# Cross-attention and mixture of experts on eight cores: shared expert first, twelve experts for all tokens at once, a new order

**Profiler page.** The page is one execution under the profiler, slowest core; times in us unless marked ns, Lnnn a source line. Parts: engine busy times, 40 slices in busy tenths (PEclk is TensorE's granted clock), DMA queues, the critical chain, the costliest instruction groups (busy, mean ns, idle before and its releaser), DMA issues.

```text
span 150.9 us, 3051 instructions; the slowest of 8 cores (148.2 to 150.9 us)
## 1 busy us (share of the span) xinstructions
PE 130.1 (86%) x1079; PEld 115.1 (76%) x1079; DVE 114.8 (76%) x290; ACT 64.6 (43%) x153; POOL 76.5 (51%) x104
## 2 busy tenths in 40 slices
PE   6778982995898939999996779799998999999992
PEld 2235651584898839989885678799998999999991
DVE  3318798899999878669999999897269538539982
ACT  3103871731767181543666452434055223333530
POOL 4505855287399148477856847620096114325420
PEclk9999996599999975899999999999999999999999
DMA  2898787916336898497403200000614400002002
GB/s 69 167 204 275 255 230 144 265 42 208 106 112 133 211 359 142 94 196 163 177 0 93 66 4 0 0 4 7 211 67 139 168 13 0 0 4 72 0 0 70
DMA packets 8915, 16.86 MB, mean 112 GB/s; under 512 B 1250, under 2 KB 4804, under 8 KB 8900
## 3 DMA queue, kind: packets, MB, share of 16 engines
q1 hardware_dynamic: 8900, 16.67, 42.4%
HBM read 16.11 MB, written 0.56 MB: 110 GB/s over the span
## 4 chain that ended last, share of the span: by engine, by line
DVE 38%; PE 33%; issue 12%; DMA 9%; SPq 3%; ACT 2%; POOL 1%; DVEq 0%; ACTq 0%; POOLq 0%
DVE h_lo L788 7%; DVE wgu_lo L315 7%; PE ffn_ps L841 6%; PE ffn_ps L842 5%; PE ffn_ps L843 5%; DMA raw<-in_weights 5%; DVE act L771 4%; DMA k_block<-in_keys 4%; PE att_ps L841 3%; PE att_ps L843 3%; PE att_ps L842 3%; DVE act L775 3%; SPq L333 3%; DVE scores L668 2%; DVE x_norm L707 2%
## 5 line engine op out<-in xcount | busy, mean ns | idle before, releaser
L841 PE MATMUL ffn_ps<-x2t_hi,w_hi 128*128 128x256 f32 x172 | 49.4, 287 | 3.8 <-DVE act L775 2.3
L842 PE MATMUL ffn_ps<-x2t_lo,w_hi 128*128 128x256 f32 x172 | 48.0, 279 | 0.0
L843 PE MATMUL ffn_ps<-x2t_hi,wgu_lo 128*128 128x256 f32 x172 | 47.9, 278 | 0.0
L490 POOL TENSOR_TENSOR act<-act,spread 128x256 f32<-128x256 f32 x32 | 25.3, 798 | 35.2 <-DVE act L775 20.7
L788 DVE TENSOR_TENSOR h_lo<-act,h_hi 128x256 fp32r<-128x256 f32 (+2 forms) x45 | 26.0, 605 | 14.0 <-ACT h_hi L609 13.8
L841 PEld LDWEIGHTS ffn_ps<-x2t_hi,w_hi 128*128 128x128 f32 x172 | 32.7, 190 | 4.8 <-issue 2.4
L842 PEld LDWEIGHTS ffn_ps<-x2t_lo,w_hi 128*128 128x128 f32 x172 | 32.6, 190 | 0.0
L843 PEld LDWEIGHTS ffn_ps<-x2t_hi,wgu_lo 128*128 128x128 f32 x172 | 32.5, 189 | 0.0
L609 ACT ACTIVATE h_hi<-act 128x256 fp32r<-128x256 f32 (+2 forms) x45 | 17.9, 409 | 25.9 <-POOL act L490 23.9
L597 ACT ACTIVATE act<-ffn_ps 128x256 f32<-128x256 f32 (+1 forms) x44 | 16.4, 379 | 23.9 <-PE ffn_ps L843 19.0
L771 DVE SCALAR_TENSOR_TENSOR act<-act,ffn_ps 128x256 f32<-128x256 f32 (+2 forms) x45 | 18.2, 405 | 5.2 <-ACT act L597 4.9
(11 more groups left out here) (113 smaller groups left out, 206.4 us busy)
## 6 DMA issues: line engine op xcount, KB each, us to landing
raw<-in_weights SPq DMA_DIRECT2D x21, 384.0 KB, 5.7
spread<-combine_rows SPq DMA_DIRECT2D x7, 512.0 KB, 5.4
k_block<-in_keys SPq DMA_DIRECT2D x16, 128.0 KB, 4.8
v_raw<-in_values SPq DMA_DIRECT2D x4, 264.0 KB, 7.1
resid<-in_x SPq DMA_DIRECT2D x4, 128.0 KB, 6.1
out<-resid SPq DMA_DIRECT2D x4, 128.0 KB, 1.8
spread_sh<-combine_rows SPq DMA_DIRECT2D x2, 128.0 KB, 7.2
raw<-in_last_gate_up SPq DMA_DIRECT2D x1, 128.0 KB, 2.1
```

Of the source, the lines that this page charges most:

```text
L490: nc.gpsimd.tensor_tensor(act[0:rows, n % HIDDEN, :], act[0:rows, n % HIDDEN, :], weight, ALU.mult).then_inc(weighted, 1)
L841: nc.tensor.matmul(out_ap, a_hi, b_hi, start=first, stop=False, skip_group_check=True)
L842: nc.tensor.matmul(out_ap, a_hi, b_lo, start=False, stop=False, skip_group_check=True)
L843: return nc.tensor.matmul(out_ap, a_lo, b_hi, start=False, stop=last, skip_group_check=True)
```

**Old kernel.**

| what | value |
|---|---|
| time, median of 3 runs | 151.71 us (151.03 to 153.22) |
| the profiled execution: time, span of its slowest core | 152.57 us, 150.9 us |
| spans of the 8 cores | 148.2 to 150.9 us |
| busy: TensorE, VectorE, GpSimd, ScalarE | 86%, 76%, 51%, 43% |
| chain that ended last: VectorE, TensorE, issue, DMA | 38%, 33%, 12%, 9% |
| DMA, all queues | 16.86 MB |

**Reference program.**

```python
def mha(q, k, v):                      # 16 heads of 16, q = layernorm(x), k = v = ctx; 64 sequences of 64
    scores = einsum('bhqd,bhkd->bhqk', qh, kh) / 4
    scores = where(causal, scores, -10000.0)
    return einsum('bhqk,bhkd->bhqd', softmax(scores), vh)

def ffn(x):                            # width 256; 16 experts of 128, top 4; shared expert of 704
    probs = softmax(x @ w_router)
    topk_w, topk_ids = top_k(probs, 4);  topk_w /= sum(topk_w)
    combine = sum(one_hot(topk_ids) * topk_w)          # tokens x 16
    act = silu(x @ w_gate[e]) * (x @ w_up[e]) * combine[:, e]
    moe = sum over e of act @ w_down[e]
    shared = (silu(x @ w_sh_gate) * (x @ w_sh_up)) @ w_sh_down
    return moe + sigmoid(x @ w_sh_expert_gate) * shared

x = x + tanh(g_xattn) * mha(layernorm(x), ctx, ctx)
x = x + tanh(g_ffn) * ffn(layernorm(x))                # everything float32
```

**Patch.** The 22 chunks are renumbered: shared slices 0 to 5, then the 16 experts. Steps are now 32: ten chunks (shared, four experts) for group 0, twelve experts for both groups at once (512 columns), then the four experts and the shared slices for group 1. Shared steps are not multiplied by a gate on GpSimd; their sums are, once, when they are added to the residual. Weights of the twelve experts share a ring of five places. The key blocks of pairs 0 and 1 are made on the chip from the values (copy, transposes, masked copies). Layer-norm centring moves partly to ScalarE, the routing has fewer operations, its weights for the first experts come from memory and not by products, and every engine's list is new.

```diff
+ONCE = SHARED_CHUNKS + QUAD
+RESIDENT, WRING = ONCE, 5
+FIRST, BOTH = ONCE, CHUNKS - ONCE
+STEPS = [(c, (0,)) for c in range(ONCE)] + [(c, (0, 1)) for c in range(ONCE, CHUNKS)] + \
+    [(c, (1,)) for c in range(SHARED_CHUNKS, ONCE)] + [(c, (1,)) for c in range(SHARED_CHUNKS)]
 ORDER = {
     "PE":
...
+        "queries:0 keys:0 score:0 queries:1 keys:1 score:1 turn0:0 turn1:0 value0:0 value1:0 turn0:1 turn1:1 "
+        "value0:1 value1:1 queries:2 project:0 score:2 route:0 project:1 gate_up:0 weigh:0 route:1 gate_up:1 "
+        "gate_up:2 weigh:1 turn0:2 turn1:2 value0:2 value1:2 gate_up:3 queries:3 down:0 score:3 gate_up:4 "
+        "project:2 gate_up:5 gate_up:6 route:2 gate_up:7 turn0:3 gate_up:8 weigh:2 turn1:3 value0:3 value1:3 "
+        "down:1 down:2 gate_up:9 project:3 down:3 down:4 route:3 gate_up:10 weigh:3 down:5 gate_up:11 down:6 "
...
-LO_ON_POOL = (6, 15, 18)
+LO_ON_POOL = (3, 7)
+HIDDEN_LO_ON_POOL = (2, 4, 5)
+MADE_KEYS = (0, 1)
+CENTER_ON_ACT = (2, 3)
...
-            for p in range(2):
-                load_x(p)
-            for p in range(2):
-                load_keys(p)
+            load_x(0)
+            load_values(0)
+            load_x(1)
+            load_values(1)
...
+            def flatten(p):          # ScalarE
+                sc.wait_ge(values_loaded[p % 2], 16)
+                nc.scalar.activation(
+                    v_flat[:, p, :, :, :].rearrange("p b k (j c) -> p b (k j) c", j=QUARTERS),
+                    v_raw[:, p % 2, :, 0:4 * HD].rearrange("p j (b c) -> p b j c", b=2),
+                    ACT.Copy).then_inc(values_flat, 1)
+            def keys(p):             # ScalarE; VectorE does the other half likewise
+                for u in range(2):
+                    last = nc.scalar.activation(k_block[:, p % 2, 0, :, 2 * SEQ * u:2 * SEQ * (u + 1)],
+                                                banks(p)["keys"][0], ACT.Copy, scale=key_side[:, u:u + 1])
...
+            def center2(p):          # ScalarE, was VectorE
+                nc.scalar.activation(x2_norm[:, :], resid[:, p, :], ACT.Identity,
+                                     bias=shift2[:, p:p + 1], scale=rstd2[:, p:p + 1]).then_inc(x2_normed, 1)
...
             def gate_up(n):
+                if n == FIRST:
+                    te.wait_ge(x2t_lo_made, PAIRS)
...
             def choose(p):
-                nc.vector.tensor_copy(top_k[:, 0:TOP_K], top8[:, 0:TOP_K]).then_inc(route_step, 1)
-                nc.vector.tensor_scalar(exponent[:, 0:EXPERTS], logits[:, 0:EXPERTS], top8[:, 0:1],
-                                        None, ALU.subtract).then_inc(route_step, 1)
+                nc.vector.tensor_scalar(less_top[:, :], top8[:, 0:1], -1.0, None, ALU.mult).then_inc(top_made, 1)
+                nc.vector.memset(top8[:, TOP_K:], FAR).then_inc(top_made, 1)
...
+            def add_sums(k):
...
                     nc.vector.scalar_tensor_tensor(
+                        out=resid[:, pair, :], in0=sums_ps[sums_of(n)[g]][p],
+                        scalar=shared_gate[:, pair:pair + 1] if shared else half_tanh[:, 0:1],
+                        in1=resid[:, pair, :], op0=ALU.mult, op1=ALU.add).then_inc(sums_added, 1)
```

More of the change, by code:

```diff
@@ L48, with is_shared, weighted_count, hidden_lo_count @@
     "PE":
[12 rows of a table removed]
[10 rows of a table added]
     "SP":
[4 rows of a table removed]
[4 rows of a table added]
     "Pool":
[9 rows of a table removed]
-    "ACT":
[12 rows of a table removed]
-    "DVE":
[13 rows of a table removed]
-}
-LO_ON_POOL = (6, 15, 18)
-WARM = {"start": 9, "queries": (2, 0), "score": (0, 1), "turn1": (0, 1), "value1": (0, 0),
[7 rows of a table added]
+    "ACT":
[12 rows of a table added]
+    "DVE":
[12 rows of a table added]
+}
+LO_ON_POOL = (3, 7)
+HIDDEN_LO_ON_POOL = (2, 4, 5)
+MADE_KEYS = (0, 1)
+CENTER_ON_ACT = (2, 3)
+WARM = {"start": 9, "keys": (0, 0), "queries": (2, 0), "score": (0, 1), "turn1": (0, 1), "value1": (0, 0),
         "turn0": (3, 2), "project": (0, 5)}
 def done(n, p=GROUP_PAIRS - 1):
-    return n + 1 if n < TAIL else TAIL + GROUP_PAIRS * (n - TAIL) + p + 1
+    return n + 1 if n < TAIL else TAIL + p + 1
+def is_shared(n):
+    return STEPS[n][0] < SHARED_CHUNKS
+def weighted_count(n):
+    return sum(not is_shared(m) for m in range(n + 1))
+def hidden_lo_count(n, p=GROUP_PAIRS - 1):
+    same = sum((m in HIDDEN_LO_ON_POOL) == (n in HIDDEN_LO_ON_POOL) for m in range(n))
+    return same + (1 if n < TAIL else p + 1)
+def home(n):
+    if n < FIRST:
+        return (n % 3,), n % UNITS
+    if n < FIRST + BOTH:
+        k = n - FIRST
+        return (2 * k % 6, (2 * k + 1) % 6), (2 * k) % UNITS
+    k = n - FIRST - BOTH
+    return (k % 5,), k % UNITS
+def units(n):
+    return set(range(home(n)[1], home(n)[1] + len(STEPS[n][1])))
+def before_in_banks(n):
+    return max([m for m in range(n) if set(home(m)[0]) & set(home(n)[0])], default=-1)
+def before_in_units(n):
+    return max([m for m in range(n) if units(m) & units(n)], default=-1)
+def weight_home(c):
+    return c if c < RESIDENT else RESIDENT + (c - RESIDENT) % WRING
+def spread_use(n):
+    c, groups = STEPS[n]
+    quad = (c - SHARED_CHUNKS) // QUAD
+    return SPREADS - 1 if quad == 0 and groups == (1,) else quad
 def lo_count(i):
     return sum((j in LO_ON_POOL) == (i in LO_ON_POOL) for j in range(i + 1))
+def sums_of(n):
+    return {g: 2 if g == 1 and is_shared(n) else g for g in STEPS[n][1]}
 def in_order(engine):
@@ new lines, in flamingo_block @@
+        x2t_lo = sb("x2t_lo", [128, KC, TOKENS], f32r)
+        spread = sb("spread", [128, 2, QUAD, TOKENS])
+        act = sb("act", [128, UNITS * GROUP])
+        h_hi = sb("h_hi", [128, UNITS * GROUP], f32r)
+        h_lo = sb("h_lo", [128, UNITS * GROUP], f32r)
+        att_ps = ps("att_ps", [128, 4, 512])
+        ffn_ps = ps("ffn_ps", [128, 4, 512])
+        ring = [ffn_ps[:, b, :] for b in range(3)] + [att_ps[:, b, :] for b in range(3)]
+        sums_ps = [[bank[:, p * D:(p + 1) * D] for p in range(GROUP_PAIRS)]
+                   for bank in (ffn_ps[:, 3, :], att_ps[:, 3, :])]
@@ new lines, in flamingo_block, with gate_and_up, hidden @@
+        sums_ps.append([ffn_ps[:, 3, 0:D], ring[5][:, 0:D]])
+        def gate_and_up(n):
+            b, rows = home(n)[0], hidden_rows(STEPS[n][0])
+            if len(b) == 2:
+                return ring[b[0]][0:rows, :], ring[b[1]][0:rows, :]
+            if STEPS[n][0] == SHARED_CHUNKS - 1:
+                return ring[b[0]][0:rows, 0:GROUP], ring[b[0]][rows:2 * rows, 0:GROUP]
+            return ring[b[0]][0:rows, 0:GROUP], ring[b[0]][0:rows, GROUP:]
+        def hidden(buffer, n, where=None):
+            first, rows = home(n)[1] * GROUP, hidden_rows(STEPS[n][0])
+            where = where or slice(0, len(STEPS[n][1]) * GROUP)
+            return buffer[0:rows, first + where.start:first + where.stop]
@@ L326, in load_keys @@
             def load_keys(p):
-                after(sp, valued[1], p - 1)
+                after(sp, scored[0], p - 1)
+                after(sp, scored[1], p - 1)
                 for q in range(2):
@@ L373, in load_spread_sh, with load_spread @@
-            def load_spread_sh(g):
-                after(sp, weighted, CHUNKS * g)
-                sp.dma_start(spread_sh[:, :], combine_dram[g, EXPERTS:COMBINE, :].broadcast_to([128, GROUP]))\
-                    .then_inc(spread_sh_loaded, 16)
+            def load_spread(q):
+                where = {0: slice(0, GROUP), SPREADS - 1: slice(GROUP, TOKENS)}.get(q, slice(0, TOKENS))
+                quad, width = q % QUADS, where.stop - where.start
+                sp.wait_ge(combine_stored, 16 if q == 0 else 16 * GROUPS)
+                if q >= 2:
+                    sp.wait_ge(weighted, weighted_count(max(n for n in range(TAIL) if not is_shared(n)
+                                                            and spread_use(n) == q - 2)))
+                rows = combine_dram[quad * QUAD:(quad + 1) * QUAD, where]
+                sp.dma_start(spread[:, q % 2, :, 0:width],
+                             rows.unsqueeze(0).broadcast_to([128, QUAD, width]))\
+                    .then_inc(spread_loaded[q % 2], 16)
@@ L527, in _ @@
                     hidden_in(n)
+                if step == "lo" and n in HIDDEN_LO_ON_POOL:
+                    hidden_lo(n)
         @block.scalar
         def _(sc):
+            def flatten(p):
[5 more added lines that the diff above has]
+            def keys(p):
+                sc.wait_ge(sides_made, QUARTERS)
+                sc.wait_ge(keys_turned, 2 * p + 1)
+                for u in range(2):
+                    last = nc.scalar.activation(k_block[:, p % 2, 0, :, 2 * SEQ * u:2 * SEQ * (u + 1)],
+                                                banks(p)["keys"][0], ACT.Copy, scale=key_side[:, u:u + 1])
+                last.then_inc(keys_made[0], 1)
             def query_copy(p):
@@ L546, in turned @@
             def turned(p, half):
+                after(sc, valued[half], p - 1)
```

(171 more changed lines are left out.)

320 lines of the change are left out of this document (132 added, 188 removed), and 90 rows, old and new, of the table ORDER.

**Predicted.** The prediction took VectorE to bound the time up to pair 3's routing, about 65 us, and TensorE the 77.6 us behind it: 142.6 us, slightly less with half the weight loads. It forecast 142 us, 136 to 148.

**Outcome.** New time over old: 0.9505, so faster.

The changed kernel takes 144.49 us (median of 4 runs, 144.41 to 144.51) where the kernel before takes 152.47 us in the same comparison (151.03 to 153.43): a ratio of 0.9505, 95% interval 0.9392 to 0.9618. It is faster, by 7 to 8 us. The profiled execution took 144.41 us; the spans of its cores are 139.1 to 142.7 us.

What follows compares the result with a forecast made beforehand.

Steps and rivals of the forecast that it cites:

- TensorE bounds the end: FFN behind pair 3's routing: 636 products of 256 columns at 117 ns, 74.6 us, with VectorE not limiting there.
- The front gives 3 us: Start of the kernel: about 3 us given back, with 1 MB of key blocks less to load and two short copies more.
- The last routing comes at 65 us: Routing of pair 3: VectorE has 38 us of work after 26 us, hence 64 us, about 65 with gaps.
- the third part: VectorE before pair 3's routing: about 16.5 us for pairs 2 and 3, and 5 us left of pairs 0 and 1.
- Behind the routing there are 77.6 us: After pair 3's routing: 74.6 us of products without attention between, plus about 3 us for last hidden step, sums and store.
- Wide steps are slightly faster: 512-token FFN steps: half the weight loads make the time slightly less, 142 us in place of 142.6.
- The strongest way to 155 us: Pair 3's small dependent operations do not shorten, VectorE's queue being full; routing 3 at 78 us, TensorE starves, time 155 us.
- The sum itself, 65 + 77.6 us: Whole kernel: routing of pair 3 at 65 us plus 77.6 us behind it gives 142.6 us.

**Why the prediction came out as it did.**

The change made the kernel faster, from 152.5 to 144.5 us (ratio 0.9505), where 142 us was forecast with a range of 136 to 148. The main cause: TensorE gets through the attention and the start of the FFN with 12.6 us less time spent on anything but FFN products. Up to the last routing product (the last pair's tokens with the router) that time is 41.7 us where it was 54.3 (median over the cores, FFN products counted at 117 ns each). Of the 12.6 us, 7.0 are time in which TensorE was idle (18.8 us before, 11.8 after); the rest are other products and a granted clock of 0.97 up to there where it was 0.92. Behind that product TensorE runs almost without a gap in both kernels, but for one wait in the changed one, with which 4 us of the gain are lost again.

- *TensorE bounds the end, at 117 ns for 256 columns, and all products keep that price.* Right. From 74 us on TensorE is busy for all of the time until the last product. With the wait described below removed, the span from the last routing product on is 78.3 us; 77.6 was forecast.
- *The front gives 3 us, as 1 MB of keys is not loaded.* Right in kind and size: the first FFN product comes 3.4 us earlier, and with the keys loaded again the kernel took 147.6 us, 3.1 more.
- *The last routing comes at 65 us, set by VectorE's 38 us of work from 26 us on.* The mechanism is borne out in part, and the term was mis-sized: the routing comes at 58.6 us, and VectorE is busy for only 29.1 of the 32.5 us until then. By its groups on core 0 (30.2 us there), the ten gates and their hidden rests took 9.6 us for 10 and the weights' rests 5.4 for 6.5; what was too large is the third part, all other operations of the pairs, 15.2 us for 21.5. The subtractions are shorter than in the rows used (from 24 to 74 us a hidden rest took 432 ns for 731, a weights' rest 796 for 937), but that is 1.5 us here. Why the small operations came out a third smaller was not looked into. With VectorE's former work put back it is busy for 32.2 of 35.7 us and the routing comes at 61.6 us, where kernels with the relieved VectorE have it at 58.6 to 60.2: it moves with VectorE's work. Waits set it as well: when GpSimd again multiplied the shared steps and waited for the routing, the routing came 2.9 us later and the kernel took 144.5 to 146.4 us against 139.1 to 140.3; with five places for hidden values in place of eight it took 143.4 to 144.8 us (all of these with the wait of the next point removed). The prediction named neither of the two.
- *Behind the routing there are 77.6 us.* This step failed: it is 82.4 us (median). The forecast had only sums of busy time there. In the event a 16-column operation of VectorE in the routing of the last pair, 0.17 us when free, took 3.5 us on every core, until GpSimd had ended five operations without a gap. Both of its inputs are in SBUF. TensorE idled for 2.7 us behind it, and on five of the eight cores its clock was then 0.79 to 0.82 over eight microseconds. One wait that keeps GpSimd back until this operation is done (on core 0 by 0.29 us) gave 139.1 and 140.3 us, 4 to 5 us less than the changed kernel. The Trainium skill, page "SBUF — State Buffer", section "Who interferes with whom", says that a VectorE instruction with two SBUF inputs contends with a GpSimd instruction that reads SBUF, and calls the port pair that the two engines share an exclusive lock; by that rule, the trace agrees on the block, and here it spans a whole row of GpSimd's operations and not one.
- *Wide steps are slightly faster for the halved weight loads.* Hardly: TensorE takes 233 ns for 512 columns, twice 117. With all wide operations as halves the kernel took 146.0 us, 1.5 more; in the stretch where the two differ it is 1.3 us.
- *The strongest way to 155 us, a chain of pair 3 that does not get shorter.* It did not come in the changed kernel. It did in the old one: with the attention moved forward by lists alone it took 158.4 and 158.8 us, with the last routing at 75.2 us.
- *The sum itself, 65 + 77.6 us.* It adds up to the end of a core's span, and the kernel's time is longer: 144.4 us in the profiled execution, where the slowest core's span is 142.7 and the median core's 141.0. In the kernel before it was 152.6, 150.9 and 149.2, so these 3.4 us could be read there; the prediction has no term for them.

Three errors meet: 142.6 us, less 6.4 for the routing forecast too late, plus 4.8 for the end forecast too short, plus some 3.5 for the term left out, is the measured 144.5. That the forecast came within 2.5 us is luck to that extent.

What the relief of VectorE is worth by itself stays partly open. Put back, its work cost nothing (142.2 us in one execution, against 144.5), since the 3.5 us wait went away at the same time; the two were not parted in one run with GpSimd held back. Against the kernel with GpSimd kept back, where that wait is gone too (139.1 and 140.3 us), it is 2 to 3 us more. How the remainder divides between the freed shared steps, the places and the order is also not settled: some 5 and 4 us are the prices of taking one away from lists made for both. One more part was never put back alone: before, TensorE spread the routing weights of the first experts over the partitions by sixteen products, 2.05 us, and waited 1.5 to 2.2 us for them ahead of the last routing; now they come from memory. By the trace of before this could be up to 4 of the 12.6 us.

**What to carry to other kernels.**

When the last engine is gapless, forecast the end as the moment at which its last input is known plus its remaining work; here that gave 77.6 for 78.3 us, once one wait was removed. Then look for what holds that moment: operations taken off the fullest engine moved it by up to 3 us, and steps that need not pass a shared engine or a late value, put first, were worth 3 us of it and some 5 us of the time. And after moving work, look at small operations on the chain for durations far above their minimum: a 16-column operation of 3.5 us cost more than the relief of VectorE brought, and one wait that opened a gap of 0.29 us on the other engine took it away.

**What the runs showed of the hardware.**

GpSimd held up a VectorE operation over a whole row of its own operations, to 3.51 us, twenty times the 0.17 us that it took in a gap of 0.29 us ahead of the same row; on core 0 it starts with one of GpSimd's operations at 61.66 us and ends with the row at 65.1 us. In the kernel before, the same operation took 0.71 us at most on any core, where one operation of GpSimd takes 0.73 us.

TensorE's price is by columns alone at these widths. The chain of the changed kernel from 100 us on has 512-column and 256-column products (start, length):
```profile
103.77 0.23 PE ffn_ps L977
104.00 0.23 PE ffn_ps L978
...
117.09 0.12 PE ffn_ps L977
...
117.45 0.12 PE ffn_ps L977
```
